# One tile of gathered rows in 64 fetched row by row by SyncE

## The edit

In each pair of rounds but the first (23 pairs), the last of the pair's 64 tiles is no longer gathered by GpSimd. SyncE reads the node number of each of the tile's 128 edges from SBUF into a register and issues a DMA of that one row from the table into `m.blank`. It does 16 such fetches after each group that it passes on. Before it passes on the pair's last group it waits until that part of the ring is free and all 128 rows have landed, moves them into the ring with one DMA and waits for that. GpSimd issues 7 gathers in place of 8 for that group.

```diff
+            SEG = P // (2 * RING)
+
+            def pass_on(count, s):
+                sp.wait_ge(landed[s], count)
+                sp.sem_inc(arrived, 1)
...
+            def fetch(pair, seg):
+
+                tile = pair * (2 * ROUND) + (2 * ROUND - 1)
+                for p in range(seg * SEG, (seg + 1) * SEG):
+                    node = sp.value_load(m.dst_of[p:p + 1, ds(tile, 1)], min_val=0, max_val=PAD_SRC)
+                    sp.dma_start(m.blank[p:p + 1, 0:ROW], m.table[ds(nc.s_assert_within(
+                        node, 0, NT * P - 1, skip_runtime_bounds_check_because="the list holds nodes"), 1), :]
+                                 ).then_inc(fetched, 16)
...
+            def hand_in(pair):
+
+                need = sp.value_load(m.needed[0:1, ds(pair * (2 * RING) + (2 * RING - 1), 1)], min_val=0, max_val=STEPS)
+                sp.wait_ge(msg_ok, need * 2 + PRIME)
+                sp.sem_inc(m.held, 1)
+                sp.wait_ge(fetched, pair * (16 * P))
+                sp.sem_inc(m.held, 1)
+                sp.dma_start(rows[:, (ROUND - 1) * ROW:ROUND * ROW], m.blank[:, 0:ROW]).then_inc(handed, 16)
+                sp.wait_ge(handed, pair * 16)
+                sp.sem_inc(m.held, 1)
+
+            for n in range(2):
                 for s in range(RING):
-                    sp.wait_ge(landed[s], (n + 1) * (16 * GT))
-                    sp.sem_inc(arrived, 1)
+                    pass_round(n, s)
+            fetch(1, 0)
+            with sp.Fori(1, GROUPS // RING // 2 - 1) as pair:
+                for j in range(2 * RING):
+                    if j == 2 * RING - 1:
+                        hand_in(pair)
+                    pass_pair(pair, j)
+                    if j < 2 * RING - 1:
+                        fetch(pair, j + 1)
+                    else:
+                        fetch_next(pair)
...
-                    for t in range(GT):
+
+                    for t in range(GT if all_tiles or s < RING - 1 else GT - 1):
                         at = (s * GT + t) * ROW
                         nc.gpsimd.indirect_dma_start(
...
-            with pool.Fori(0, rounds // 2) as pair:
+            for n in range(2):
+                round_of(n, n, True)
+            with pool.Fori(1, rounds // 2) as pair:
                 for q in range(2):
-                    round_of(pair * 2 + q, q, True)
+                    round_of(pair * 2 + q, q, True, q == 0)
```

More of the change, by code:

```diff
@@ L847, in attention_and_route @@
         pair_of = lambda p: range(2 * p, min(2 * p + 2, CT))
-        index_ok = sem("e_index")
+        index_ok, fetched, handed = sem("e_index"), sem("e_fetched"), sem("e_handed")
+        ROUND = RING * GT
         landed = [sem(f"e_land{r}") for r in range(RING)]
@@ L885, in _, with pass_round @@
             sp.dma_start(g_row[:, :], gate_b.rearrange("(a n) -> a n", a=1)).then_inc(g_in, 16)
-            with sp.Fori(0, GROUPS // RING) as n:
-                for s in range(RING):
-                    sp.wait_ge(landed[s], (n + 1) * (16 * GT))
-                    sp.sem_inc(arrived, 1)
+            SEG = P // (2 * RING)
+            def pass_on(count, s):
+                sp.wait_ge(landed[s], count)
+                sp.sem_inc(arrived, 1)
+            def pass_round(n, s):
+                pass_on((n + 1) * (16 * GT), s)
@@ new lines, in pass_pair @@
+            def pass_pair(pair, j):
+                q, s = divmod(j, RING)
+                if s < RING - 1:
+                    pass_round(pair * 2 + q, s)
+                else:
+                    pass_on(pair * (16 * (2 * GT - 1)) + (16 * (GT + 1), 16 * 2 * GT)[q], s)
+            def fetch(pair, seg):
[5 more added lines that the diff above has]
+                                 ).then_inc(fetched, 16)
@@ new lines, in fetch_next @@
+            def fetch_next(pair):
+                tile = pair * (2 * ROUND) + (4 * ROUND - 1)
+                for p in range(0, SEG):
+                    node = sp.value_load(m.dst_of[p:p + 1, ds(tile, 1)], min_val=0, max_val=PAD_SRC)
+                    sp.dma_start(m.blank[p:p + 1, 0:ROW], m.table[ds(nc.s_assert_within(
+                        node, 0, NT * P - 1, skip_runtime_bounds_check_because="the list holds nodes"), 1), :]
+                                 ).then_inc(fetched, 16)
+            def hand_in(pair):
[7 more added lines that the diff above has]
+                sp.sem_inc(m.held, 1)
@@ new lines, in _ @@
+            for n in range(2):
+                for s in range(RING):
+                    pass_round(n, s)
[7 more added lines that the diff above has]
+                        fetch(pair, j + 1)
+                    else:
+                        fetch_next(pair)
@@ L891, in _ @@
+            last = GROUPS // RING // 2 - 1
+            for j in range(2 * RING):
+                if j == 2 * RING - 1:
+                    hand_in(last)
+                pass_pair(last, j)
+                if j < 2 * RING - 1:
+                    fetch(last, j + 1)
+            for s in range(RING):
+                pass_on(GROUPS // RING * 16 * GT - (0 if s < RING - 1 else 16 * last), s)
             sp.sem_inc(arrived, AHEAD)
@@ L896, in _, with round_of @@
         def _(pool):
-            ROUND = RING * GT
             def take_index(n, q):
                 nc.gpsimd.tensor_copy(index[q][:, :], m.dst_of[:, ds(n * ROUND, ROUND)]).then_inc(index_ok, 1)
-            def round_of(n, q, more):
+            def round_of(n, q, more, all_tiles=True):
                 for s in range(RING):
```

## The computation

```python
xn = _layernorm(x, axis=-1)
# graph attention, called with row=src, col=dst
h = (x @ W).reshape(n, NHEAD, OUT_FEATS)
e = h_l[row] + h_r[col]
e = jnp.where(e > 0, e, ALPHA * e)
ex = jnp.exp(e - m[row])
att = ex / (denom[row] + 1e-16)
msg = att[:, :, None] * h[col]
out = jax.ops.segment_sum(msg, row, num_segments=n)
...
x = x + gnn(xn) + mixer(xn)
x = x + ffn(_layernorm(x))
```

## Baseline

| what | value |
|---|---|
| median of 3 runs | 3153.1 us (3151.73 to 3154.01) |
| the profiled execution | 3159.76 us, its span 3158.1 us |
| granted TensorE clock, mean | 0.877 |
| GpSimd busy | 1936.1 us (61%) |
| VectorE busy | 2037.3 us (65%) |
| TensorE matmul busy | 2418.2 us (77%) |
| gathers | 1568, mean 958 ns of GpSimd |

### One profiled run, no edit

One profiled execution on the slowest core, in us unless ns is written; L12 is line 12 of the kernel. 1 busy time (PEld: TensorE's weight loads), 2 busy tenths in 40 slices (PEclk: granted clock), 3 DMA queues, 4 the chain that ended last, 5 costly groups with the idle time before them and its releaser, 6 DMA issues. The chain is left out here.

```text
span 3158.1 us, 46058 instructions
## 1 busy us (share of the span) xinstructions
PE 2418.2 (77%) x11793; PEld 1823.8 (58%) x11794; DVE 2037.3 (65%) x3990; ACT 843.0 (27%) x3275; POOL 1936.1 (61%) x1956
## 2 busy tenths in 40 slices
PE   5585566477787878777777778787688784999998
PEld 4342333366666666666666666666577673566565
DVE  5899898766666666666666666666788873335344
ACT  4474344111111111111111111111232321333332
POOL 1395566277777777777777777777777775111111
PEclk9798888688888888888888888888888885999999
DMA  8100000044444444434444443433344453111210
GB/s 260 61 1 0 1 1 1 26 110 109 111 109 111 110 111 110 111 109 109 111 110 111 110 111 109 111 109 109 103 126 113 124 167 104 59 48 62 88 53 7
DMA packets 136754, 284.65 MB, mean 90 GB/s; under 512 B 29996, under 2 KB 81086, under 8 KB 136536
## 3 DMA queue, kind: packets, MB, share of 16 engines
q0 software_dynamic: 80816, 219.53, 25.4%
q1 hardware_dynamic: 39840, 47.08, 4.7%
q10 hardware_dynamic: 16008, 17.00, 1.6%
HBM read 251.75 MB, written 35.58 MB: 91 GB/s over the span
## 5 line engine op out<-in xcount | busy, mean ns | idle before, releaser
L917 POOL DMA_INDIRECT e_rows<-node_table,e_index x1568 | 1502.7, 958 | 472.9 <-issue 438.5
L1308 PE MATMUL ps<-e_msgsb,e_hotsb 128*128 128x260 f32 x3904 | 1045.5, 428 | 4.1
L1308 PEld LDWEIGHTS ps<-e_msgsb,e_hotsb 128*128 128x128 f32 x3904 | 829.0, 218 | 166.6 <-DVE e_msgsb L1007 18.9
L1007 DVE TENSOR_TENSOR e_msgsb<-e_rows,ps 128x1024 f32<-128x1024 f32 x490 | 574.2, 1212 | 0.3 <-ACT ps L1165 0.3
L986 DVE TENSOR_REDUCE e_vals<-ps 128x64 f32<-128x192 f32 x245 | 86.8, 354 | 561.6 <-SPq L889 543.1
L1165 ACT ACTIVATE ps<-e_rawsb 128x32 f32<-128x32 f32 x245 | 49.2, 201 | 1459.1 <-DVE e_rawsb L994 1459.1
L1297 PE MATMUL ps<-src_parts,e_hottr 128*128 x1960 | 88.5, 175 | 391.3 <-ACT e_hottr L1157 384.8
L1286 PE MATMUL ps<-ident,e_hotsb 128*128 128x128 f32 x1968 | 334.8, 325 | 41.2 <-DVE e_hotsb L976 18.4
L1297 PEld LDWEIGHTS ps<-src_parts,e_hottr 128*128 128x128 bf16 x1960 | 72.8, 97 | 461.2 <-issue 451.3
L1488 POOL DMA_INDIRECT out_x<-acc,xt_all x64 | 65.0, 1016 | 418.9 <-DVE acc L1632 417.7
L1286 PEld LDWEIGHTS ps<-ident,e_hotsb 128*128 128x128 f32 x1968 | 263.8, 165 | 57.8 <-DVE e_hotsb L963 35.2
(11 more groups left out here) (230 smaller groups left out, 2501.5 us busy)
## 6 DMA issues: line engine op xcount, KB each, us to landing
e_rows<-node_table,e_index POOLq DMA_INDIRECT x1568
xt_all<-in_L_ffn_w SPq DMA_DIRECT2D x12, 1024.0 KB
expert_slots<-blank SPq DMA_DIRECT2D x1, 7930.0 KB
node_table<-n_row SPq DMA_DIRECT2D x7, 910.0 KB, 4.4
xt_all<-expert_slots SPq DMA_DIRECT2D x7, 910.0 KB
m_xn<-in_x ACTq DMA_DIRECT2D x48, 128.0 KB
acc<-in_x SPq DMA_DIRECT2D x6, 896.0 KB, 11.6
out_x<-acc ACTq DMA_DIRECT2D x6, 896.0 KB
```

What stands on the lines that cost most here:

```text
L917: nc.gpsimd.indirect_dma_start(out=rows[:, at:at + ROW], out_offset=None, in_=m.table, in_offset=bass.IndirectOffsetOnAxis(ap=index[q][:, ...
L1007: nc.vector.tensor_tensor(msg[:, buf, t, 0:D].rearrange("p t (h d) -> p t h d", h=HEADS), part[:, t, 0:D].rearrange("p t (h d) -> p t h d" ...
L1308: ins = nc.tensor.matmul(ps_out[buf][:, 0:ROW], hot[:, hot_buf, t * P:(t + 1) * P], msg[:, buf, t, :], start=t == 0, stop=t == GT - 1)
```

## Expected

GpSimd's gather stream was taken to bound the stage, with SyncE as the new bound after the change: 128 fetches at 0.93 us plus 5 us make a pair 124 us, not 81; 23 pairs add 1000 us, giving 4150 us, range 3122 to 4700.

## On the chip

Slower: a run takes 67.1% more time than it did.

The kernel got slower by two thirds: 5267.4 us (median of 4 runs, 5255.7 to 5281.3) against 3152.4 us (4 runs), a ratio of 1.671 with a 95% interval of 1.666 to 1.677. The profiled execution has a span of 5255.0 us.

A forecast was written before the change was run, and what follows sets the result against it.

The forecast's parts named there:

- What bounds the stage before: Edge stage: GpSimd's stream of 1568 gathers, one each 1.27 us, sets the pace; VectorE's longest wait is for SyncE's group message.
- the forecast gain: GpSimd's stream: one gather fewer in each of 23 pairs, 23 x 1.27 = 29 us off the path that sets the end.
- SyncE becomes the bound: SyncE passes on every group, sixteen fetches apart; if 128 fetches take over 80 us, it holds back all 64 tiles.
- the price of a fetch: On SyncE: register read 0.5 to 0.75 us, one-row issue 0.30 us without registers; together estimated at 0.93 us.
- the sum: SyncE's pair: 0.93 us a fetch, 119 us for 128, plus 5 us in series: 124 us in place of 81.
- The hand-over: End of each pair: waiting for the last rows, then one transfer, put at 5 us in series.
- The other side: On SyncE: fetches fit in 0.62 us, SyncE keeps up, all 29 us come off: 3124 us; chance of faster 0.24.
- The case: The way to 3124 us: a register read on SyncE takes 0.25 us, so a fetch fits in 0.62 us.
- the rows I used: VectorE's second comparison came 1.66 us after the first, two register reads hidden under it, bounding a read only from above.
- the register reads have no row of their own: Profile before: no row gives a register read's cost, so it was estimated from VectorE's first comparison, which waited 1.73 us.
- the lower end: Whole kernel: 3122 us, the bottom of the range, which takes in SyncE keeping up with the fetches.

## Afterwards

### Why the prediction was right about the side and wrong about the size

I predicted 4150 us with a range of 3122 to 4700, and 0.71 for slower. It took 5267.4 us.

- **What bounds the stage before: right.** I said that GpSimd's stream of gathers does and that VectorE waits for it. With only 32 of the 128 rows fetched, 23 gathers fewer were worth 28.6 us; the forecast gain was 29.
- **SyncE becomes the bound: right, and it is the main cause.** SyncE passes on the arrival of every group and works off sixteen fetches between two of them, each 1.30 us where 0.62 us would fit. A pair of rounds, in which SyncE passes on eight groups, takes 172.7 us in place of 80, and VectorE's wait for SyncE grew by 2109 us, from 543 to 2652. Without the register reads, with the same 128 one-row DMAs from fixed addresses, the kernel took 3125.2 us; with 64 rows in place of 128 it took 3361.4 us, which makes 1.29 us a fetch.
- **The step that failed is the price of a fetch (register read, address steps and issue of a one-row DMA): 0.93 us in the sum, 1.30 us measured.** 0.37 us x 128 x 23 is 1090 us of the 1117 that were missing. The two main parts were near: an issue was put at 0.30 us and took 0.29 alone, a read was put at 0.5 to 0.75 us and took 0.68 with its register steps alone. The sum had nothing for the steps that turn a node number into an address (0.12 us), though it quoted two issues with register addresses that start 0.66 us apart. And it took the two parts as if they didn't touch each other. Alternating them costs 0.20 us more: a read takes 443 ns behind an issue and 272 ns behind another read. With eight reads first and then eight issues, and nothing else changed, the kernel took 4680.3 us. (With the quoted 0.66 us as the issue's price the sum would have come to 1.29 us a fetch, partly by chance: a one-row issue with a register address takes 0.415 us behind another, and the alternation is in no row of before.)
- **The hand-over, the transfer of the finished tile into the ring with its waits, was put at 5 us a pair and took 3.2,** but 2.9 us more go at the place where SyncE's loop jumps back, for which the sum had nothing. Together that is 6 us, some 25 us more than forecast over 23 pairs.
- **The other side, a kernel of 3124 us, needed a fetch below 0.62 us.** That mechanism is real: with the 128 DMAs from fixed addresses the kernel ends at 3125 us, and with real fetches of only 32 rows at 3126. But a fetch here has twice that price. The case put a read at 0.25 us. The bare read is near that, 272 ns in a row, but with its register steps and the gaps it is 0.68. The case needed a lower bound for that step, and the rows I used bounded it only from above.
- **I wrote that the register reads have no row of their own. That was false.** The trace of before has them, on the source lines of VectorE's and TensorE's own register reads. The read of VectorE's plan, with the median ns in the middle:

```profile
L1030 DVEq FUSED_REGOPS  x391: 53/190/196, 628.8 to 2608.4; - x196
L1030 DVEq TENSOR_LOAD <-plan x244: 298/304/325, 628.4 to 2608.0; - x122
```

A read of 304 ns, a register step of 190 ns in the median behind it and 300 ns for an issue are already 0.79 us, before the address steps. If SyncE reads as VectorE does (it took 272 to 443 ns), that line alone makes the case for 3124 us nearly void and takes the lower end off the range.

The Trainium skill's page "DMA: Bandwidth & Descriptors", section "Latency and other measured facts", puts a floor of about 600 ns under a `tensor_load`. The traces disagree: a read here takes 272 ns in the median in a row and 443 ns behind an issue, and only with its register steps does one come to 0.68 us. An estimate from that page's figure, 0.6 us for a read and 0.3 us for an issue, is 0.9 us a fetch, above the 0.62 us that fit, so the sign of this change would have come out as measured.

Still open is what makes a read behind an issue 0.17 us longer. It isn't the DMAs on their way: with 32 rows fetched, a read 5.1 us after the start of the last issue, with only a wait for a group between, still took 441 ns. Nor is every read behind an issue long: behind the transfer of 128 rows into the ring, whose landing SyncE waits for, it took 279 ns. What the sequencer does in that time no run shows.

```profile
L916 SPq TENSOR_LOAD <-dst_of x1: 279/279/279, 1039.0 to 1039.0; - x1
```

### What to carry to other kernels

Before work is given to an engine that "only waits", count its sequencer's instructions per item: one row fetched at an address from memory cost 1.30 us of SyncE here, and 128 of them replaced one gather that cost GpSimd 1.25 us. An idle engine that also passes on the signal for the main path is on that path, and its slack per signal (10 us here) is the budget. If values must be read into registers, read several, then issue several: reading eight and then issuing eight was worth 0.20 us per fetch.

### What the runs showed of the hardware

- A register read's price depends on what stands before it in the same sequence: on SyncE 443 ns in the median when each followed a one-row DMA issue, also 5.1 us after it, and 272 ns when they followed each other. The issue too was shorter in a row, 225 in place of 255 ns.
- A register read costs more than its own time: with its register steps, a range check and the gaps, 272 ns became 0.68 us from one to the next.
- SyncE's loop cost 2.4 to 2.7 us at each jump back where its body held the fetches of 128 rows, and also where it held 64 of them. With 32 rows, and with 128 DMAs from fixed addresses, it was 0.2 us.
- 128 one-row DMAs of 1 KB in a pair of rounds, beside GpSimd's gathers, were no burden: 0.29 us of SyncE each, and GpSimd's gathers kept their 946 ns in the median. With them the kernel gained 29.2 us, which is GpSimd's 1.25 us for each of the 23 gathers taken away. So far this agrees with the Trainium skill's page "Trainium Kernel Development and Optimization", section "Key Constraints", by which DMAs from different issuing engines share the same 16 DMA engines and what another issuing engine saves is only issue time. That the engines are shared no run here shows.
- TensorE's granted clock sank with its load, from 0.88 to 0.69 in the mean from 1200 to 2200 us, where its matmuls were busy 782 us before and 406 after. With no one waiting for TensorE there, that cost nothing that shows.
